# Splitting the q, k, v weight loads by head, and sharing the first turn's key and query transfers between SyncE and ScalarE

### What does this kernel compute?

```python
def cascaded_attn(xw, ...):                      # per 14x14 window, N = 196 positions
    chunks = jnp.split(xw, 4, axis=1)            # 4 heads, 64 channels each
    feat = chunks[0]
    for i in range(4):
        if i > 0:
            feat = feat + chunks[i]              # a head's input is the last head's output + its chunk
        q, k, v = split(conv1x1(feat, Wqkv[i], bqkv[i]), [16, 32], axis=1)
        q = depthwise_conv_5x5(q, Wdw[i]) + bdw[i]
        attn = softmax(einsum('bcn,bcm->bnm', q, k) * SCALE + bias[i])
        feat = einsum('bdm,bnm->bdn', v, attn)
        feats.append(feat)
    return conv1x1(relu(concat(feats)), Wproj, bproj)

src2 = local_window_attn(src)                    # pad 40x40 to 42x42, 9 windows per image
x = layernorm(src + src2)
out = layernorm(x + conv1x1(gelu(conv1x1(x, Wfc1, bfc1)), Wfc2, bfc2))   # 256 -> 2048 -> 256
```

### What was edited?

The weights of head 0 are loaded in the place where those of all heads were, by three smaller transfers. The weights of heads 1 to 3 are loaded by three transfers after the first pieces of the perceptron's weights, and TensorE waits for them ahead of the first product of head 1. In the first turn alone, ScalarE issues the second key transfer and the second q transfer (that of `q_hi` to row 2), ahead of its copy of the second turn's q product; SyncE issues the rest.

```diff
--- before.py
+++ after.py
@@ -340,6 +340,7 @@
         hid, acc, stat_bank = (bank[1], bank[3]), (front, qps), (bank[0], bank[2])
 
 
+        s_heads = sem("other_heads_weights_loaded")
         s_wq, s_vec, s_wk, s_wv = sem("wq_loaded"), sem("vecs_loaded"), sem("wk_loaded"), sem("wv_loaded")
         s_tab = sem("bias_ident_loaded")
         s_gate, v_gate = sem("sync_waited"), sem("vector_waited")
@@ -486,7 +487,8 @@
                 else:
                     await_(g_set, 2)
                 await_(v_ks, t.chunks0 + CHUNKS)
-                for h in range(2):
+
+                for h in range(1 if t.t == 0 else 2):
                     rows = slice(64 * h, 64 * h + 64)
                     sp.dma_start(k_blocks[t.t % 2][rows, h, :, :].bitcast(F32), k_all[rows, :, :].bitcast(F32)).then_inc(s_kst, 16)
 
@@ -499,16 +501,19 @@
 
                     await_(s_set, 8)
                 for n, (row, part) in enumerate(((0, q_hi), (2, q_hi), (1, q_lo))):
+                    if t.t == 0 and n == 1:
+
+                        continue
                     if n != 1:
                         await_(v_qs, t.t * 2 + n // 2 + 1)
                     sp.dma_start(q_stack[t.t % 2][row:P:ROWS, :, :].bitcast(F32), part[:, :].bitcast(F32)).then_inc(s_qst, 16)
 
-            QW = HEADS * (P + ROWS - 1)
+            QW, QH = HEADS * (P + ROWS - 1), P + ROWS - 1
             load_x(0, 0)
-            sp.dma_start(wq[:, :, :].rearrange("p a b -> p (a b)"), wqkv[:, 0:QW]).then_inc(s_wq, 16)
+            sp.dma_start(wq[:, 0, :], wqkv[:, 0:QH]).then_inc(s_wq, 16)
             sp.dma_start(vecs[:, :], vec[:, :]).then_inc(s_vec, 16)
-            sp.dma_start(wk[:, :, :].rearrange("p a b -> p (a b)"), wqkv[:, QW:QW + HEADS * P]).then_inc(s_wk, 16)
-            sp.dma_start(wv[:, :, :].rearrange("p a b -> p (a b)"), wqkv[:, QW + HEADS * P:QW + 2 * HEADS * P]).then_inc(s_wv, 16)
+            sp.dma_start(wk[:, 0, :], wqkv[:, QW:QW + P]).then_inc(s_wk, 16)
+            sp.dma_start(wv[:, 0, :], wqkv[:, QW + HEADS * P:QW + HEADS * P + P]).then_inc(s_wv, 16)
             load_x(1, 0)
             sp.dma_start(nbias[:, :, :, :].rearrange("p a b c -> p (a b c)"), bias[:, :]).then_inc(s_tab, 16)
 
@@ -518,6 +523,9 @@
             load_x(2, 0)
             for n in range(PER_TURN):
                 load_piece(n)
+
+            for w, c, n in ((wq, 0, QH), (wk, QW, P), (wv, QW + HEADS * P, P)):
+                sp.dma_start(w[:, 1:HEADS, :].rearrange("p a b -> p (a b)"), wqkv[:, c + n:c + HEADS * n]).then_inc(s_heads, 16)
             for t in ALL_TURNS:
                 if t.t == TURNS - 1:
 
@@ -583,6 +591,9 @@
                 if t.t > 0:
 
                     pe.wait_ge(a_v, t.chunks0)
+                if t.head == 1 and t.g == 0:
+
+                    pe.wait_ge(s_heads, 48)
                 for p in range(GROUP):
                     mm = pe.matmul(front[:, 0:N], wq[:, t.head, ROWS - 1 - p:ROWS - 1 - p + P], x_in[t.g][:, p, :],
                                    start=p == 0, stop=p == GROUP - 1)
@@ -813,7 +824,18 @@
             act.wait_ge(s_vec, 16)
             act.wait_ge(s_set, 6)
 
+            def first_stacks():
+
+                act.wait_ge(g_set, 2)
+                act.wait_ge(v_ks, CHUNKS)
+                act.dma_start(k_blocks[0][64:P, 1, :, :].bitcast(F32), k_all[64:P, :, :].bitcast(F32)).then_inc(s_kst, 16)
+                act.wait_ge(s_set, 8)
+                act.wait_ge(v_qs, 1)
+                act.dma_start(q_stack[0][2:P:ROWS, :, :].bitcast(F32), q_hi[:, :].bitcast(F32)).then_inc(s_qst, 16)
+
             def copy_q(t):
+                if t.t == 1:
+                    first_stacks()
                 act.wait_ge(p_q, t.t + 1)
                 if t.t >= 1:
```

### What did one profiled run look like?

One profiled execution on the slowest core, in us unless ns is written; L12 is line 12 of the kernel. 1 busy time (PEld: TensorE's weight loads), 2 busy tenths in 40 slices (PEclk: granted clock), 3 DMA queues, 4 the chain that ended last, 5 costly groups with the idle time before them and its releaser, 6 DMA issues.

```text
span 523.4 us, 8984 instructions; the slowest of 8 cores (521.9 to 523.4 us)
## 1 busy us (share of the span) xinstructions
PE 477.9 (91%) x2872; PEld 414.3 (79%) x2872; DVE 318.6 (61%) x857; ACT 299.7 (57%) x627; POOL 290.8 (56%) x358
## 2 busy tenths in 40 slices
PE   5498898888888989999999999999999999999992
PEld 3387787777778869998888888888888888888991
DVE  8879999999999572364364537444743464242433
ACT  4469888888999675453534354425434444434441
POOL 5878888887656105543555364546453644464450
PEclk9879999999999999999999999999999999999996
DMA  8544455544324413021002101110311020001010
GB/s 199 167 112 107 101 130 124 122 119 105 91 54 107 110 36 83 1 41 41 0 9 63 41 0 41 39 41 1 50 30 23 2 62 1 0 1 40 2 41 23
DMA packets 33180, 30.85 MB, mean 59 GB/s; under 512 B 5515, under 2 KB 27403, under 8 KB 33133
## 3 DMA queue, kind: packets, MB, share of 16 engines
q1 hardware_dynamic: 33133, 30.27, 23.7%
HBM read 16.15 MB, written 6.89 MB: 44 GB/s over the span
## 4 chain that ended last, share of the span: by engine, by line
PE 71%; DVE 17%; issue 4%; ACT 3%; DMA 1%; SPq 1%; DVEq 0%; POOL 0%; POOLq 0%; ACTq 0%
PE bank L749 27%; PE bank L762 26%; DVE conv L1000 7%; DVE nscore L1042 4%; PE bank L655 3%; PE bank L688 3%; PE bank L587 3%; PE bank L625 2%; PE bank L720 2%; PE bank L638 2%; ACT prob L871 2%; DVE room L1027 1%; PE bank L725 1%; PE bank L612 1%; DVE attended L1056 1%
## 5 line engine op out<-in xcount | busy, mean ns | idle before, releaser
L1289 POOL TENSOR_TENSOR room<-x_in,h_hi 128x504 fp32r<-128x504 f32 (+2 forms) x112 | 140.4, 1253 | 156.7 <-ACT x_in L925 82.2
L922 ACT ACTIVATE h_hi<-bank,vecs 128x504 fp32r<-128x504 f32 (+2 forms) x112 | 72.0, 643 | 170.8 <-PE bank L749 170.8
L762 PE MATMUL bank<-h_hi,w2h 128*128 128x504 f32 (+2 forms) x224 | 82.9, 370 | 0.1
L762 PE MATMUL bank<-room,w2h 128*128 128x504 f32 (+2 forms) x224 | 82.9, 370 | 0.0
L762 PE MATMUL bank<-h_hi,w2l 128*128 128x504 f32 (+2 forms) x224 | 82.8, 370 | 0.0
L925 ACT ACTIVATE x_in<-bank,vecs 128x504 f32<-128x504 f32 (+2 forms) x112 | 71.1, 635 | 0.0
L655 PE MATMUL bank<-vt,probt 98*98 98x98 f32 x576 | 63.1, 253 | 0.0
L871 ACT ACTIVATE prob<-nscore,nmax 98x196 f32<-98x196 f32 x144 | 57.8, 451 | 5.2 <-DVE nmax L1042 4.3
L749 PE MATMUL bank<-room,w1h 128*128 128x504 f32 x192 | 59.9, 393 | 0.0
L655 PEld LDWEIGHTS bank<-vt,probt 98*98 98x98 f32 x576 | 57.8, 170 | 0.2
L625 PE MATMUL bank<-room 128*98 128x392 f32 x72 | 31.6, 439 | 27.6 <-DVE nmax L1042 22.2
(11 more groups left out here) (133 smaller groups left out, 925.6 us busy)
## 6 DMA issues: line engine op xcount, KB each, us to landing
x_in<-in_xa SPq DMA_DIRECT2D x12, 294.0 KB, 4.6
room<-room SPq DMA_DIRECT2D x24, 147.0 KB, 2.5
room<-room SPq DMA_DIRECT2D x36, 98.0 KB, 2.0
relu_d<-relu SPq DMA_DIRECT2D x18, 147.0 KB, 4.0
proj_in<-relu_d SPq DMA_DIRECT2D x9, 168.0 KB, 3.6
y<-in_xr SPq DMA_DIRECT2D x9, 168.0 KB, 3.9
out<-r SPq DMA_DIRECT2D x9, 168.0 KB, 2.4
y<-in_xr SPq DMA_DIRECT2D x6, 196.0 KB, 3.6
```

Source lines behind the costliest of these rows:

```text
L762: mm = pe.matmul(acc[c][:, 0:T], w[:, f, c * P:(c + 1) * P], x[:, (p * FB + f) % HRING, 0:T], start=f == 0 and n == 0, stop=f == FB - 1 an ...
L922: act.activation(h_hi[:, b % HRING, 0:T], hid[f % 2][:, 0:T], ACT.Gelu, bias=col("b1", f)).then_inc(a_g, 1)
L1289: pool.tensor_tensor(h_lo[:, b % HRING, 0:T], h_f[b % 3][:, 0:T], h_hi[:, b % HRING, 0:T].bitcast(F32), ALU.subtract).then_inc(g_hl, 1)
```

### What were the times without the change?

| what | before |
|---|---|
| measured time, median of 3 runs | 526.19 us (525.7 to 526.36) |
| the profiled execution: its time, and its span | 525.17 us, 523.4 us |
| TensorE busy | 477.9 us, 91% of the span |
| VectorE busy | 318.6 us, 61% |
| ScalarE busy | 299.7 us, 57% |
| GpSimd busy | 290.8 us, 56% |
| granted TensorE clock, mean of the profiled core | 0.981 of full |
| transfer engines' busy share from 4 to 8 us, 8 to 12, 12 to 16 | 0.94, 0.97, 0.60 |
| VectorE busy from 8 to 12 us, 12 to 16, 16 to 20, 20 to 24 | 4.00, 3.90, 3.99, 2.78 us of 4 |

### What was predicted before the run?

VectorE was taken to bound the kernel before the first scores. Gains of 0.6 us from the weights and 0.9 us from the shared transfers gave 526.2 - 1.5 = 524.7 us, between 523.7 and 526.0 us.

### Did it help?

New time over old: 0.9968, so close to no change.

The kernel with the change took 524.94 us, the kernel before beside it 526.51 us: a ratio of 0.9968, 95% interval 0.9958 to 0.9979. That is 0.32% or 1.7 us faster, interval 1.1 to 2.2 us.

A forecast was written before the change was run, and what follows sets the result against it.

The forecast's parts named there:

- The first q product waits for the q weights, and starts 0.6 us earlier: Before the query convolution: with smaller q weights, product, copy and convolution start about 0.7 us earlier, counted as 0.6 for latency.
- The window tile was to become the last to land: At the kernel's start: with 66 KB of q weights, the first window tile, landing at about 3.6 us, should land last.
- the bound of 0.81 us: VectorE's idle time before its first convolution tap at 7.33 us, said to allow just the 0.7 us earlier start.
- One q transfer on ScalarE and one key transfer off SyncE bring the stacks 0.9 us earlier: Before the first scores: last q transfer issued 0.6 us earlier, first q transfer about 0.3 us earlier, together 0.9 us.
- ScalarE's two issues cost nearly nothing: Before ScalarE's copy at 15.83 us: it idles 2.66 us there, so its two issues cost nearly nothing.
- The held-back weights cost nothing: Other heads' weights: first used in the fourth turn, issued before SyncE's key transfer; nothing counted for them.
- What is won before the first scores stays to the end: After the first scores: VectorE's 1.22 us wait moves along, later turns are chained, so about 1.5 us should stay.
- The strongest counter-case: Held-back 590 KB delays stacks or next pieces about 1.5 us, or later data wait: stays 526.2 us; within 0.2% chance 0.25.

### Why was the prediction right, and which step missed?

The prediction was 524.7 us, faster, with 1.5 us gained from two terms, 0.6 us from the weights and 0.9 us from the shared transfers. Measured: 524.94 us, 1.7 us gained (1.1 to 2.2). The total held; of its two terms one was low and the other about twice too high. In part that is luck: the two errors are of opposite sign, and at the first scores the lead is 1.20 us, not 1.5. The interval of the time gained holds both.

**The main cause of the gain** is the shorter first fill, and the larger share of it is the weights: the q weights land earlier because less is loaded with them. With the weights split by head alone the kernel is faster by 0.23% (interval 0.14 to 0.32), 1.2 us; with the transfers shared alone by 0.12% (0.02 to 0.22), 0.6 us; with both by 0.32%. In that same order the first scores start 0.89, 0.46 and 1.20 us earlier, as means over the cores. The split takes 196 KB off the q weights and 384 KB off the k and v weights issued behind them; which of the two makes the q weights land earlier, no run here separates.

**"The first q product waits for the q weights, and starts 0.6 us earlier": the wait was right, the size a little low, and its reason did not hold.** It started at 4.96 us before and at 4.23 us after (0.72 us earlier), and at 4.08 to 4.25 us in the four other kernels with the weights split. The window tile was to become the last to land, but on all 8 cores the product still waited for the q weights, until 3.82 us on the earliest core and 4.91 us on the latest. The size was also read from one core, core 3, whose q weights had landed in 3.14 us. Core 0 of the same execution, in the chain (start us, duration us, what) and in the timeline, with the idle time in brackets:

```profile
1.18 3.99 DMA wq<-in_wqkv
```

```profile
8.17 0.48 DVE L994 TENSOR_SCALAR conv<-bank,vecs 128x196 f32<-128x196 f32 x1 [1.66 <-ACT bank L822]
```

Its q weights took 3.99 us, and VectorE idled 1.66 us there before its first tap, not 0.81. The slowest core of an execution need not be the one with the longest wait at its start, so the bound of 0.81 us held for one core only.

**"One q transfer on ScalarE and one key transfer off SyncE bring the stacks 0.9 us earlier": the step that failed.** The issue did come 0.96 us earlier after the copy of `q_hi` (1.17 us instead of 2.13). But I took the time to landing as fixed, at 1.98 us. With two queues issuing at once the last q transfer takes 2.5 us, so 0.48 us are left. In the run that shares only the key transfer the q transfers go out one by one and the last takes 1.98 us: 0.31 us gained. In the run that shares only the q transfer 0.35 us are gained, from an issue that comes 0.64 us earlier. The issue time was saved and half of it was paid back in transfer time. The Trainium skill, "DMA: Bandwidth & Descriptors", section "Issuing engines are not separate DMA queues", says that transfers started by different engines run on the same 16 DMA engines and interleave there. By that rule, the traces agree: while the last q transfer is in flight the transfer engines are busy 0.59 of the time where SyncE issues all three, and it takes 2.0 us; they are busy 0.92 of the time with ScalarE's transfer beside it, and it takes 2.5 us. Which part of the shared path it waits for, no run here separates.

**"ScalarE's two issues cost nearly nothing": right.** Its two issues, 0.55 and 0.60 us, lay inside its wait before the next copy, which grew from 2.66 to 3.34 us. That copy started 1.16 us after VectorE's copy of `q_hi` instead of 0.85 us, so 0.31 us later in the sequence, but nothing waited for it.

**"The held-back weights cost nothing": right.** Issued behind the stacks instead of ahead of them, they give 0.9967 where the change gives 0.9968. The prediction put them at 590 KB; they are 580.

**"What is won before the first scores stays to the end": right.** The wait of VectorE for the second turn's keys stayed at 1.22 us: it did not absorb the lead but moved with it, and so did the turns behind: the sixth turn's q product started 1.38 us earlier (73.52 to 72.14 us, mean of the cores). The spans, averaged over cores and executions, are shorter by 1.22 us with the split alone and by 0.59 us with the sharing alone (522.93 to 521.70 and 522.33 us). Both are somewhat more than the lead at the first scores, 0.89 and 0.46 us; the intervals of the two ratios are wide enough for that. The strongest counter-case, that the held-back loads or a later wait on data swallow the lead, did not come.

### What carries over to other kernels?

In a first turn that nothing hides, load only what the first product reads, and put the rest behind the first work that is waited for: here 66 KB of q weights in place of 262, with the k and v weights behind them cut in the same way, were worth 0.7 to 0.9 us at the first product, and the lead stayed to the end. A second issuing engine saved issue time here, not transfer time: count the issue that falls away, then look at how busy the transfer engines become when the transfers overlap; here half of 0.96 us was paid back. Read such a start on all cores, since the one that ends last need not be the one that started late.

### What was not expected of the hardware?

After the first turn's gap on TensorE the granted clock comes back at a time that differs from core to core, and on some cores it falls once more. This is worth more than the whole effect of the change. The changed kernel's windows of core 0 and then of core 6 (start and end of the stretch, its length, busy time of PE, PEld, DVE, ACT and POOL, PEclk, DMA share, GB/s):

```profile
20.00:22.00 2.00, 2.00 (x9) 1.65 (x8) 1.25 (x4) 1.97 (x5) 1.78 (x4) 0.50 0.93 214
22.00:25.00 3.00, 1.12 (x8) 0.85 (x7) 3.00 (x14) 2.73 (x8) 2.56 (x6) 0.90 0.18 58
25.00:26.00 1.00, 0.82 (x7) 0.80 (x8) 0.64 (x4) 1.00 (x3) 0.86 (x2) 1.00 0.00 0
26.00:32.00 6.00, 6.00 (x58) 5.56 (x57) 5.22 (x24) 5.43 (x15) 5.61 (x9) 1.00 0.59 143
```

```profile
20.00:22.00 2.00, 2.00 (x10) 1.94 (x9) 0.82 (x2) 1.53 (x4) 1.33 (x3) 0.54 0.87 224
22.00:25.00 3.00, 1.32 (x10) 0.86 (x8) 3.00 (x13) 2.66 (x8) 2.70 (x6) 1.00 0.31 86
25.00:26.00 1.00, 0.38 (x1) 0.39 (x2) 0.90 (x6) 1.00 (x4) 0.84 (x2) 0.63 0.00 0
26.00:32.00 6.00, 6.00 (x33) 5.85 (x33) 3.20 (x14) 3.25 (x9) 4.31 (x5) 0.50 0.49 112
```

Both had idled on TensorE before the scores and start at 0.50 of full, which is 1.2 GHz. Core 6 is back at the full 2.4 GHz even a little before core 0. But between 25 and 26 us its clock falls again, after 3 us in which TensorE was busy for 1.32 us, and stays at 0.50 until 32 us. Core 0, with TensorE busy for 1.12 of the same 3 us, keeps the full clock, and from 26 to 32 us it gets through 58 matmuls where core 6 gets through 33, with TensorE busy all the time on both. Of the other cores two rise and fall again as core 6 does, and four stay at 0.50 until 27 to 30 us. The kernel before shows the same on its core 0: 1.00 from 24 to 26 us, 0.50 from 28 to 30 us. The third q product starts at 28.12 us on core 0 and at 31.20 us on core 6, and their spans end at 519.4 and 523.1 us. So core 6 was the slowest here although its q product had started among the earliest (3.84 us), and 3.1 of the 3.7 us between the two spans were there by the third turn. The Trainium skill, "TensorE: Matmul & The Clock Gate", section "What's actually happening", says that the clock gate's throttled state is the default and that activity releases it; the traces agree as far as both cores start low and come to full clock. What decides which core comes back early, and which falls again, stays open.
